# Attention layer: the null key's score taken from the scaled queries, not from folded columns of the query weights

## The chip, the cores and the metric

The kernel runs on the eight cores of one Trainium2 chip. Each core computes one of the eight batch entries with the same program. The time of a run is that of its slowest core, in microseconds (us). Three runs of the kernel before gave a median of 167.69 us (166.9 to 185.0).

## The reference

For each batch entry `x` is 512 rows of 512. The layer adds to `x` a causal attention with 16 heads of 64, whose keys and values are shared by all heads, and with one more key, the null key, whose score has a bias of its own:

```python
xn = ln(x, g_norm)                       # rows normalised
q = (xn @ Wq)                            # 16 heads of 64
k, v = split(xn @ Wkv)                   # 64 + 64, one pair for all heads
k, v = [null_k; k], [null_v; v]
q, k = l2norm(q) * q_scale, l2norm(k) * k_scale
sim = q k^T * 8 + [null_bias, h[i - j]]  # h: a three-layer net on the distance
attn = softmax(causal(mask(sim)))
return x + ln((attn @ v) @ Wout, g_out)
```

For one row and one head the score of the null key is therefore the scaled `q` times one fixed row of 64 numbers (`nk_row`: the normalised null key with both scales and the 8 in it), plus a bias.

## The kernel before, in words

All matrix products of float32 data are made of two parts, a high and a low one (`_hi`, `_lo`, rounded to fp32r), as three products: hi·hi, hi·lo, lo·hi. A high part is a copy on ScalarE (ACT) that rounds (`hi_...`); a low part is a subtraction on VectorE (DVE) or GpSimd (POOL) (`lo_...`).

The work has these stages. (1) The bias net: moments of a line (`line_net`, `scale_net`), the hidden product of 512x512 (`hidden_product`, `hidden_low`; its weights `w1` lie in halves of `wo_hi`, `wo_lo`, its inputs in `ot_hi`, `ot_lo`, its results in `pts`), its normalisation (`stats`, `mean`, `root_hidden`, `centre`), and a table (`turn_hidden`, `silu`, `table_product`, `finish_table`) that is written to memory and read back shifted as the bias of each head pair. (2) `x` is normalised and turned (`turn_x`, `hi_x`, `lo_x`). (3) Eight query tiles n = 0..7, for two halves c of the heads (eight heads each) and four tiles t of 128 rows: `project_q` (12 matmuls of 512 columns), `square_q` (ACT), `sum_q` (DVE), `root_q` (POOL: a power of -0.5), `scale_q` (DVE: `qf` = q times the root), `hi_q` (ACT), `lo_q`, `turn_q` (TensorE), `drain_q` (ACT). (4) Keys and values for all four row tiles: `keys_values` (48 matmuls), `square_k`, `take_kv`, `root_k`, `scale_k`, `copy_k`, `lo_k`, `turn_k`, `drain_k`, `flip_v`, `drain_v`. (5) Eight head pairs of 8 tiles: `scores` (TensorE) into one of three PSUM banks, `add_bias` (DVE: bias, then the minimum with the null score `nsn`), `exponent` (ACT), `turn` (transposes), `drain` (PSUM to SBUF, on ACT or DVE), `pv`; beside them on POOL `null_distance`, `denominator`, `spread`. (6) The output product (`out`), and the null value's share (`null_values`, `out_null`).

The null score before: on POOL `null_key_weights` (L1208) multiplies each of eight 128x512 blocks of `Wq` by `nk_row`; on DVE `null_weights` (L1454) sums each group of 64. That gives 16 columns, which stand ahead of the 128 columns of `Wkv` in `wkv_in` (`KV` = 144, L22). `hi_wkv` (L961) waits for all eight sums. `keys_values` (L688) then gives the unscaled null scores with the keys and values, `take_kv` (L1489) copies them to `nsr`, and `null_scores` (L1223) multiplies them by the root of the query tile and subtracts the bias.

The order of each engine's work is written out by hand in one list, `SCHEDULE` (L58), through which every engine goes and takes its own entries; the number behind a colon is the tile, and `@vector`, `@gpsimd` or `@scalar` says which engine does it. The order of DMA issues on SyncE's queue is in the code and not in the list. The four PSUM banks used ahead of the pairs are given out in the order in which the list names their uses (L130 to L146). Each engine works strictly in its order, and waits on semaphores.

Of the kernel before, what the change touches and what calls it, by code (L numbers as in the profile page):

```python
# [21 lines left out]
KV = H + 2 * DH  # L22
# [40 lines left out]
    fill_ones:0 scale_net:3 lo_hidden:0 normalise_x:0 add_b1:0 add_b1:1 add_b1:2 add_b1:3 null_key_weights:0 line_net:1 line_net:2
    hi_w1:0 line_net:3 hi_hidden:0 hi_hidden:1 hi_hidden:2 hi_wq:0 silu_net:0 silu_net:1 hi_hidden:3 silu_net:2 silu_net:3 hi_wq:1
    hi_w1:1 normalise_x:1 lo_hidden:1 lo_wq:0@vector normalise_x:2 normalise_x:3 lo_wq:1@vector lo_wq:2@gpsimd lo_hidden:2
    lo_w1:1@vector lo_hidden:3 lo_x:0 lo_x:1 null_weights:0 hidden_product:0 hidden_product:1 hidden_low:0 hidden_low:1 hidden_low:2
# [4 lines left out]
    hi_wq:7 place_null_value:2 project_q:0 project_q:1 lo_x:2 null_weights:1 lo_wq:3@vector stats:0 stats:1 mean:0 stats:2 mean:1
    mean:2 lo_x:3 stats:3 null_weights:2 mean:3 centre:0 centre:1 centre:2 centre:3 null_key_weights:5 null_key_weights:6
    null_key_weights:7 sum_q:0 null_weights:3 null_weights:4 null_weights:5 null_weights:6 sum_q:1 null_weights:7 turn_hidden:0
    turn_hidden:1 turn_hidden:2 turn_hidden:3 square_q:0 silu:0 silu:1 silu:2 silu:3 square_q:1 table_product:0 scale_q:0
    place_mask:0 scale_q:1 project_q:2 project_q:3 turn_q:0 keys_values:0 keys_values:1 turn_q:1 lo_wkv:0 sum_q:2 sum_q:3
    lo_wq:4@vector finish_table:0 root_q:0 root_q:1 scale_q:2 lo_wq:5@vector lo_wq:6@vector take_kv:0 scale_q:3 lo_q:0@gpsimd
    lo_q:1@gpsimd scale_k:0 lo_wo:0@vector lo_q:2@vector lo_k:0 lo_q:3@vector root_q:2 root_q:3 lo_wq:7@gpsimd hi_q:0 hi_wkv:0
    square_q:2 hi_q:1 place_null_value:3 square_q:3 hi_q:2 square_k:0 drain_q:0 hi_wo:1 square_k:1 hi_q:3 copy_k:0 square_q:4
    drain_q:1 project_q:4 project_q:5 turn_k:0 turn_q:2 turn_q:3 square_q:5 drain_k:0 sum_q:4 sum_q:5 lo_wo:1@vector scale_q:4
    root_k:0 null_scores:0 null_scores:1 root_q:4 root_q:5 null_scores:2 null_scores:3 lo_q:4@gpsimd root_q:6 first_pair:0 scale_q:5  # L80
    project_q:6 drain_q:2 drain_q:3 hi_q:4 drain_v:0 square_q:6 exponent:0 exponent:1 exponent:2 exponent:3 exponent:4
    null_distance:0 null_distance:1 flip_v:0 scores:0 scores:1 scores:2 scores:3 scores:4 null_values:0 scores:5 null_scores:4
    null_scores:5 null_scores:6 lo_q:5@gpsimd denominator:0 fill:2 denominator:1 add_bias:0 add_bias:1 sum_q:6 first_null_values:0
    add_bias:2 add_bias:3 add_bias:4 scale_q:6 add_bias:5 add_bias:6 add_bias:7 hi_q:5 exponent:5 exponent:6 drain_q:4 exponent:7
    hi_q:6 null_exponent:0 null_exponent:1 drain:0@vector drain:1@vector add_bias:8 sum_q:7 add_bias:9 invert:0 invert:1 add_bias:10
    add_bias:11 scores:6 turn:0 scores:7 turn:1 turn_q:4 square_q:7 project_q:7 scale_q:7 scores:8 turn:2 turn_q:5 turn:3 scores:9
# [1649 lines left out]
```

## Time and profile before

| what | value |
|---|---|
| median of three runs | 167.69 us |
| profiled execution, whole | 167.77 us |
| its span on core 0, the slowest | 165.5 us (other cores 163.6 to 164.9) |
| busy: TensorE, VectorE, ScalarE, GpSimd | 148.3, 118.2, 105.3, 80.6 us |
| first matmul of the hidden product, core 0 | 15.95 us |
| first projection of a query tile | 31.3 us |
| first scores | 64.9 us |
| last matmul | 159.9 us |

The span goes from the first to the last instruction on the slowest core. Line numbers (L...) are those of the kernel before. Where a group of a view says "idle before" or "waited for", the name behind the arrow is what ended the wait.

### The profile page before, as it was taken

The page shows a single profiled execution, that of the slowest core. Times are in us where ns is not written, and L with a number is a line of the kernel's source. Part 1 is how long each engine was busy: PE and PEld are TensorE (multiplying, and loading weights), DVE is VectorE, ACT ScalarE, POOL GpSimd, SP SyncE. Part 2 cuts the span into 40 slices and gives each one's busy share as a digit, 9 for nine tenths or more (in the row PEclk, how much of TensorE's full clock was granted, in tenths as well). Part 3 has the DMA queues.
Part 4 walks back from the last instruction along what each step waited for, and adds up shares of the span by engine and source line. Part 5 has one row for each costly group of instructions (what it writes and reads, how often), then busy time and mean ns, then how long its engine had stood idle before and what let it go on. Part 6 is the DMA issues. An engine that isn't in the chain of part 4 may idle for free.

```text
span 165.5 us, 3131 instructions; the slowest of 8 cores (163.6 to 165.5 us)
## 1 busy us (share of the span) xinstructions
PE 148.3 (90%) x921; PEld 105.2 (64%) x921; DVE 118.2 (71%) x323; ACT 105.3 (64%) x259; POOL 80.6 (49%) x154
## 2 busy tenths in 40 slices
PE   0537999998999999799999999999999999999970
PEld 0534788865789876376574657475656757588850
DVE  2787998999885995968787988665668673032693
ACT  0817948616437467999999899879879786340000
POOL 5044706999786448457632996505230524230311
PEclk9999999999999999999999999999999999999998
DMA  2999914500000651037091502743080000000032
GB/s 78 203 241 260 271 40 132 189 0 2 0 4 8 138 118 32 6 40 245 0 218 71 158 4 63 226 96 126 16 210 0 2 6 2 0 0 0 0 145 108
DMA packets 8770, 14.31 MB, mean 86 GB/s; under 512 B 1307, under 2 KB 2160, under 8 KB 8754
## 3 DMA queue, kind: packets, MB, share of 16 engines
q1 hardware_dynamic: 8710, 14.11, 31.6%
q8 instruction: 7, 0.11, 0.3%
q14 instruction: 9, 0.07, 0.2%
q10 hardware_dynamic: 44, 0.01, 0.0%
HBM read 12.11 MB, written 1.09 MB: 80 GB/s over the span
## 4 chain that ended last, share of the span: by engine, by line
PE 71%; ACT 6%; DMA 6%; POOL 5%; DVE 4%; issue 4%; SPq 2%; DVEq 0%; POOLq 0%; ACTq 0%
PE ps_o L809 12%; PE ps_pt L784 11%; PE ps_g L824 7%; PE ps_s L824 7%; DMA pr<-L_cond_w 6%; PE ps_s L774 5%; PE ps_s L775 4%; PE ps_s L728 4%; PE ps_g L728 3%; PE ps_o L728 3%; PE ps_g L697 3%; PE ps_pt L794 2%; PE ps_s L660 2%; PE ps_pt L660 2%; ACT pr L1048 1%
## 5 line engine op out<-in xcount | busy, mean ns | idle before, releaser
L1543 DVE CUSTOM_DVE_ANT_0 pr<-ps_s,tb,nsn 128x512 f32<-128x512 f32 (+1 forms) x64 | 33.2, 545 | 11.5 <-PE ps_s L775 10.5
L1048 ACT ACTIVATE pr<-pr,mn 128x512 f32<-128x512 f32 (+1 forms) x64 | 35.2, 552 | 1.2 <-DVE mn L1543 0.7
L784 PE MATMUL ps_pt<-ident,pr 128*128 128x128 f32 x160 | 22.9, 275 | 0.3 <-ACT pr L1048 0.2
L784 PEld LDWEIGHTS ps_pt<-ident,pr 128*128 128x128 f32 x160 | 18.0, 140 | 5.9 <-ACT pr L1048 2.5
L809 PE MATMUL ps_o<-pts,v 128*64 128x512 f32 (+3 forms) x128 | 21.2, 446 | 0.1
L774 PE MATMUL ps_s<-ka,qa 128*128 128x512 f16 (+1 forms) x64 | 18.6, 302 | 1.4 <-DVE mn L1543 1.3
L775 PE MATMUL ps_s<-kb,qb 65*128 65x512 f16 (+1 forms) x64 | 18.4, 300 | 0.0
L1061 ACT ACTIVATE pts<-ps_pt 128x512 f32<-128x512 f32 x23 | 13.3, 591 | 7.5 <-PE ps_pt L784 6.1
L1185 POOL TENSOR_TENSOR rq<-qssg,half 128x8 f32<-128x8 f32 x8 | 13.9, 1749 | 7.7 <-DVE qssg L1477 7.6
L809 PEld LDWEIGHTS ps_o<-pts,v 128*64 128x64 f32 x128 | 7.6, 136 | 9.9 <-issue 9.1
L1558 DVE COPY pts<-ps_pt 128x512 f32<-128x512 f32 x17 | 11.6, 688 | 3.1 <-PE ps_pt L784 1.8
L1238 POOL TENSOR_TENSOR dn<-nsn,mn 128x4 f32<-128x4 f32 x16 | 3.2, 199 | 20.6 <-DVE mn L1543 20.6
L1048 ACT ACTIVATION_READ_ACCUMULATOR pr<-pr,mn 128x1 f32 x64 | 12.1, 189 | 0.0
L774 PEld LDWEIGHTS ps_s<-ka,qa 128*128 128x128 f16 x64 | 6.2, 97 | 8.5 <-DVE mn L1543 3.6
L1566 DVE TENSOR_TENSOR of<-ps_o,rb 128x512 f32<-128x512 f32 x8 | 5.5, 688 | 7.7 <-ACT rb L1068 6.8
L1252 POOL COPY rrw<-rr 128x256 f32<-128x256 f32 x16 | 6.8, 425 | 8.0 <-DVE rr L1551 8.0
L1011 ACT ACTIVATE qn<-qf 128x512 f16<-128x512 f32 x8 | 5.0, 623 | 6.6 <-DVEq L1487 6.6
L775 PEld LDWEIGHTS ps_s<-kb,qb 65*128 65x128 f16 x64 | 6.3, 98 | 1.8
L473 POOL TENSOR_TENSOR qn<-qf,qn 128x512 f16<-128x512 f32 x6 | 7.0, 1173 | 0.5 <-ACT qn L1011 0.4
L485 POOL TENSOR_TENSOR xt_lo<-of,xt_hi 128x512 fp32r<-128x512 f32 x3 | 3.9, 1288 | 7.0 <-ACT xt_hi L1075 6.9
L468 POOL TENSOR_TENSOR wq_lo<-qa,wq_hi 128x512 fp32r<-128x512 f32 x2 | 2.6, 1293 | 7.8 <-ACT wq_hi L959 6.5
L1245 POOL TENSOR_TENSOR den<-rs,pn 128x4 f32<-128x4 f32 x16 | 3.2, 199 | 6.2 <-ACT pr L1048 4.2
(271 smaller groups left out, 399.9 us busy)
## 6 DMA issues: line engine op xcount, KB each, us to landing
tb<-bias_rows SPq DMA_DIRECT2D x8, 512.0 KB, 4.8
xs<-x SPq DMA_DIRECT2D x8, 256.0 KB, 4.6
qa<-L_cond_Wq SPq DMA_DIRECT2D x4, 512.0 KB, 14.2
xs<-L_cond_Wout SPq DMA_DIRECT2D x4, 512.0 KB, 5.5
pr<-L_cond_w SPq DMA_DIRECT2D x2, 512.0 KB, 10.4
qb<-qa SPq DMA_DIRECT2D x7, 128.0 KB, 2.2
out<-xs SPq DMA_DIRECT2D x3, 256.0 KB, 2.0
wkv_in<-L_cond_Wkv SPq DMA_DIRECT2D x1, 256.0 KB, 14.5
```

What stands on the lines that cost most here:

```text
L473: eng.tensor_tensor(qn[:, n % 2, :, DH:], qf[:, n % 2, :].rearrange("p (h d) -> p h d", h=HC), qn[:, n % 2, :, 0:DH], ALU.subtract).then_i ...
L728: mm = pe.matmul(bank[:], xt[:, k, r], w[:, k, cols], start=k == 0 and xt is xt_hi and w is wq_hi, stop=k == KC - 1 and xt is xt_lo)
L774: pe.matmul(o, qa[:, 2 * p + h, r], ka[:, N - S_N[t]:], start=True, stop=False)
L775: pe.matmul(o, qb[p % 2][:, h, r], kb[0:DH + 1, N - S_N[t]:], start=False, stop=True).then_inc(qk_ps, 1)
L784: mm = pe.transpose(ps_pt[n % 2][:, col + (t - b) * P:col + (t - b + 1) * P], pr[:, slot(p, h), S_AT[t] + (t - b) * P:S_AT[t] + (t - b + 1 ...
L809: mm = pe.matmul(ps_o[h * DH:(h + 1) * DH, b * P:N], v[:, b, :], pts[:, (GROUPS * p + g) % PSLOTS, col:col + (T - b) * P], start=b == 0, s ...
L824: pe.matmul(end_banks[t][:], o(q)[:, r], w[:, q, :], start=q == 0 and w is wo_hi and o is ot_hi, stop=False)
L1048: act.activation(e, e, ACT.Exp, bias=mn[:, s, t:t + 1], scale=-1.0, accum_out=rs[:, s, t:t + 1]).then_inc(exp_done, 1)
L1061: act.activation(pts[:, n % PSLOTS, :], ps_pt[m % 2][:], ACT.Copy).then_inc(pt_drained[m % 2], 1)
L1185: pool.tensor_tensor(dst, src, half[0:dst.shape[0], 0:width], ALU.pow).then_inc(ready, 1)
L1543: dve.tensor_tensor_reduce(pr[:, s, S_AT[t]:S_AT[t] + S_N[t]], ps_s[i % SBANKS][:, 0:S_N[t]], tb[p % 2][:, h, 0:S_N[t]], 1.0, nsn[:, t, 2 ...
L1558: dve.tensor_copy(pts[:, n % PSLOTS, :], ps_pt[m % 2][:]).then_inc(pt_drained[m % 2], 1)
```

## The change

Three things change. The eight blocks of `Wq` are no longer folded with the null key. Instead, once a query tile has been scaled, POOL multiplies `qf` by `nk_row` (`null_product`, into the tile `qsq` that held the squares) and DVE sums groups of 64 (`null_sum`); `null_scores` only subtracts the bias. `KV` becomes 128, and `hi_wkv` no longer waits for sums. The list is written anew from its first entry to its last. Waits follow: `square_q` of tile n waits for `null_sum` of n - 2 (before: `sum_q` of n - 2), `scale_q` for `null_product` of n - 2.

```diff
-KV = H + 2 * DH
+KV = 2 * DH
...
             def hi_wkv():
                 act.wait_ge(wkv_loaded, 16)
-                act.wait_ge(wn_made, 2 * KC)
...
             def square_q(n):
-                wait(act, qss_made, n - 1)
+                wait(act, nsq_made, n - 1)
...
-            def null_key_weights(n):
-                c, k = divmod(n, KC)
+            def null_product(n):
                 if n == 0:
                     drained(pool, "cs", 0)
-                pool.wait_ge(wq_loaded[n // 2], 16)
-                pool.tensor_tensor(prod[k].rearrange("p (c h d) -> p c h d", c=CH, h=HC)[:, c],
-                                   wq_in[:, c, k, :].rearrange("p (h d) -> p h d", h=HC),
+                pool.wait_ge(qf_made, n + 1)
+                pool.wait_ge(qss_made, n + 1)
+                pool.tensor_tensor(qsq[:, n % 2, :].rearrange("p (h d) -> p h d", h=HC),
+                                   qf[:, n % 2, :].rearrange("p (h d) -> p h d", h=HC),
                                    nk_row.unsqueeze(1).broadcast_to([P, HC, DH]), ALU.mult).then_inc(prod_made, 1)
...
             def null_scores(n):
-                pool.tensor_tensor(nsq[:, n % 2, :], nsr[:, t, heads], rq[:, n, :], ALU.mult).then_inc(nsq_made, 1)
                 pool.wait_ge(nsq_made, n + 1)
                 pool.tensor_tensor(nsn[:, t, heads], nsq[:, n % 2, :], nb_row[:, heads], ALU.subtract).then_inc(nsn_ready, 1)
...
-            def null_weights(n):
-                c, k = divmod(n, KC)
+            def null_sum(n):
                 dve.wait_ge(prod_made, n + 1)
-                dve.tensor_reduce(wkv_in[:, k, c * HC:(c + 1) * HC], prod[k].rearrange("p (c h d) -> p c h d", c=CH, h=HC)[:, c],
-                                  AX.X, ALU.add).then_inc(wn_made, 1)
+                wait(dve, nsn_ready, n - 1)
+                dve.tensor_reduce(nsq[:, n % 2, :], qsq[:, n % 2, :].rearrange("p (h d) -> p h d", h=HC), AX.X, ALU.add).then_inc(nsq_made, 1)
...
             def take_kv():
-                    dve.tensor_copy(nsr[:, 2 * j:2 * j + 2, :], kv[:, :, 0:H]).then_inc(nsr_ready, 1)
```

The lists up to the first pairs, as each engine meets its own entries (before, then after, cut to the entries that the steps below name):

```
before, TensorE  turn_ends cast_null turn_roots add_b1:0-3 hidden_product:0 ... project_q:0 project_q:1 turn_hidden:0-3 table_product
                 project_q:2 project_q:3 turn_q:0 keys_values:0 keys_values:1 turn_q:1 project_q:4 project_q:5 turn_k turn_q:2 turn_q:3
                 project_q:6 flip_v scores:0-4 null_values:0 scores:5 scores:6 turn:0 scores:7 turn:1 turn_q:4 project_q:7 scores:8
after, TensorE   add_b1:0-3 turn_roots cast_null hidden_product:0 hidden_product:1 turn_ends ... project_q:0 project_q:1 turn_hidden:0-3
                 project_q:2 table_product project_q:3 keys_values:0 turn_q:0 turn_q:1 keys_values:1 project_q:4 project_q:5 turn_k
                 turn_q:2 turn_q:3 null_values:0 project_q:6 scores:0 flip_v scores:1-6 turn_q:4 turn:0 turn:1 scores:7 scores:8 project_q:7

before, ScalarE  line_net:2 hi_w1:0 line_net:3 hi_hidden:0 ... drain_q:3 hi_q:4 drain_v square_q:6 exponent:0-4 first_null_values hi_q:5
after, ScalarE   line_net:1 hi_w1:0 hi_hidden:0 line_net:2 ... drain_q:3 first_null_values hi_q:4 drain_v square_q:6 exponent:0-1 hi_q:5

before, VectorE  lo_x:1 null_weights:0 lo_x:2 null_weights:1 lo_wq:3 stats:0 ... lo_x:3 stats:3 null_weights:2 mean:3 centre:0-3 sum_q:0
                 null_weights:3-6 sum_q:1 null_weights:7 scale_q:0 ... scale_q:5 add_bias:0
after, VectorE   lo_x:0 lo_wq:0 lo_x:1 lo_x:2 lo_hidden:3 lo_x:3 stats:0 ... centre:0-3 sum_q:0 ... scale_q:2 lo_wq:6 scale_q:3 lo_wq:7
                 take_kv lo_q:2 lo_q:3 null_sum:2 scale_k null_sum:3 lo_k sum_q:4 ... scale_q:5 null_sum:4 add_bias:0 ... add_bias:6
                 scale_q:6 add_bias:7 add_bias:8 drain:0 null_sum:5 invert:0 null_sum:6 drain:2 sum_q:7 add_bias:9

before, GpSimd   lo_wq:2 null_key_weights:1-4 root_hidden:0-2 ... null_key_weights:5-7 root_q:0 root_q:1 lo_q:0 lo_q:1
after, GpSimd    root_q:0 root_q:1 null_product:0 null_product:1 lo_q:0 null_scores:0 root_q:2 root_q:3 null_product:2 null_product:3
                 root_k null_scores:1 lo_wo:1 fill:2 root_q:4 null_scores:2 null_scores:3 root_q:5 null_product:4 lo_q:4 null_scores:4
                 root_q:6 lo_q:5 null_distance:0 null_product:5 null_product:6 null_distance:1 denominator:0 lo_q:6 denominator:1
```

Over the pairs the drains are shared out anew: of forty, ScalarE had 23 and VectorE 17; now 19 and 21.

## Rows read from the trace of the kernel before

**Rows 1.** The page's busy times and shares of the span, by engine.
```profile
PE 148.3 (90%) x921; PEld 105.2 (64%) x921; DVE 118.2 (71%) x323; ACT 105.3 (64%) x259; POOL 80.6 (49%) x154
```
**Rows 2.** The page's chain that ended last, by engine.
```profile
PE 71%; ACT 6%; DMA 6%; POOL 5%; DVE 4%; issue 4%; SPq 2%; DVEq 0%; POOLq 0%; ACTq 0%
```
**Rows 3.** Windows: stretch, length, busy (instructions) by engine, clock, DMA share, GB/s.
```profile
64.90:80.00 15.10, 13.98 (x99) 8.41 (x97) 11.23 (x36) 14.36 (x37) 9.42 (x19) 1.00 0.33 88
80.00:95.00 15.00, 14.64 (x119) 9.25 (x117) 12.44 (x40) 13.95 (x40) 7.44 (x18) 1.00 0.44 122
95.00:110.00 15.00, 14.72 (x101) 8.77 (x99) 11.49 (x39) 13.90 (x45) 8.95 (x20) 1.00 0.30 85
...
125.00:140.00 15.00, 15.00 (x105) 10.30 (x101) 9.61 (x32) 11.71 (x40) 4.68 (x16) 1.00 0.01 3
```
**Rows 4.** Pieces of the chain: start, length, engine, tile, line.
```profile
3.62 9.97 DMA pr<-L_cond_w
13.62 1.06 ACT wo_hi L939
14.68 0.70 ACT pts L906
```
**Rows 5.** TensorE's waits from 31.3 to 64.9 us: total, times, longest.
```profile
PE ps_s L674 <- DVE pts L1420: 0.5, 1, 0.5
PE ps_o L728 <- DVEq L1452: 0.3, 1, 0.3
PE ps_g L685 <- ACT pr L945: 0.2, 1, 0.2
```
**Rows 6.** TensorE's waits on core 4, one of them.
```profile
PE ps_o L728 <- DVEq L1452: 1.3, 1, 1.3
```
**Rows 7.** Groups by shape: a product (POOL) and a sum (DVE).
```profile
L1214 POOL TENSOR_TENSOR rb<-qa,cast_rows 128x512 f32<-128x512 f32 x2 | 2.6, 1287 | 0.0
...
L1458 DVE TENSOR_REDUCE wkv_in<-of 128x8 f32<-128x512 f32 x2 | 1.4, 678 | 0.1
```
**Rows 8.** TensorE's timeline: start, length, line, tiles.
```profile
12.84 1.22 PE L627 MATMUL ps_s<-b_parts,ones_r 2*128 2x512 f32 x2
13.86 1.05 PE L627 MATMUL ps_pt<-b_parts,ones_r 2*128 2x512 f32 x2
...
64.46 0.59 PE L705 MATMUL ps_s<-vst,flip 128*128 128x256 f32 x2
...
67.66 1.06 PE L753 MATMUL ps_g<-xs,nv_blk 128*32 128x512 f32 x8
```
**Rows 9.** More pieces of the chain: keys and values, fp32 transposes.
```profile
48.02 5.37 PE ps_g L697 x48
...
91.11 0.88 PE ps_pt L784 x8
```
**Rows 10.** ScalarE's timeline around the first exponentials.
```profile
65.98 1.28 ACT L1048 ACT_TABLE_LOAD   x1
67.27 0.72 ACT L1048 ACTIVATE pr<-pr,mn 128x512 f32<-128x512 f32 x1
...
70.17 0.57 ACT L1032 ACTIVATE nv_sum<-ps_g 128x512 f32<-128x512 f32 x1
```
**Rows 11.** ScalarE's drains of turned probabilities, whole span.
```profile
L1061 ACT ACTIVATE pts<-ps_pt 128x512 f32<-128x512 f32 x23 | 13.3, 591 | 7.5 <-PE ps_pt L784 6.1
```
**Rows 12.** Timelines of VectorE and GpSimd, 67 to 76 us.
```profile
74.87 0.75 DVE L1543 CUSTOM_DVE_ANT_0 pr<-ps_s,tb,nsn 128x512 f32<-128x512 f32 x1 [1.76 <-PE ps_s L775]
...
67.95 1.64 POOL L1185 TENSOR_TENSOR rq<-qssg,half 128x8 f32<-128x8 f32 x1 [2.12 <-DVE qssg L1477]
...
71.99 0.20 POOL L1238 TENSOR_TENSOR dn<-nsn,mn 128x4 f32<-128x4 f32 x1 [2.24 <-DVE mn L1543]
...
73.46 1.16 POOL L473 TENSOR_TENSOR qn<-qf,qn 128x512 f16<-128x512 f32 x1
```
**Rows 13.** VectorE's low parts of Wq: shortest, median, longest (ns).
```profile
L468 DVE TENSOR_TENSOR wq_lo<-qa,wq_hi x3: 679/680/1161, 21.1 to 29.6; 128x512 fp32r<-128x512 f32 x3
```

More of the change, by code:

```diff
@@ L63 @@
[L63 to L66, printed above, removed]
@@ L71 @@
[L71 to L74, printed above, removed]
@@ L75 @@
[L75 to L86, printed above, removed]
@@ new lines @@
+    turn_hidden:2 turn_hidden:3 hi_wkv:0 square_q:0 square_q:1 root_q:0 root_q:1 project_q:2 table_product:0 place_null_value:1
+    hi_wo:0 silu:0 silu:1 silu:2 silu:3 project_q:3 null_product:0 null_product:1 lo_wo:0@vector lo_wkv:0 scale_q:0 scale_q:1
+    finish_table:0 null_sum:0 null_sum:1 sum_q:2 sum_q:3 hi_q:0 hi_q:1 square_q:2 square_q:3 lo_q:0@gpsimd lo_q:1@vector scale_q:2
+    lo_wq:6@vector keys_values:0 drain_q:0 hi_wq:7 hi_q:2 hi_q:3 turn_q:0 turn_q:1 keys_values:1 project_q:4 project_q:5 scale_q:3
@@ new lines @@
+    lo_wq:7@vector null_scores:0 root_q:2 root_q:3 null_product:2 null_product:3 root_k:0 null_scores:1 square_k:0 square_k:1
+    hi_wo:1 place_null_value:2 place_null_value:3 drain_q:1 take_kv:0 lo_q:2@vector lo_q:3@vector null_sum:2 scale_k:0 null_sum:3
+    lo_wo:1@gpsimd lo_k:0 sum_q:4 sum_q:5 copy_k:0 square_q:4 square_q:5 drain_k:0 turn_k:0 turn_q:2 turn_q:3 null_values:0 fill:2
+    root_q:4 null_scores:2 null_scores:3 root_q:5 scale_q:4 first_pair:0 scale_q:5 drain_q:2 drain_q:3 project_q:6 null_product:4
@@ new lines @@
+    lo_q:4@gpsimd null_scores:4 first_null_values:0 hi_q:4 drain_v:0 square_q:6 null_sum:4 add_bias:0 add_bias:1 scores:0 flip_v:0
+    scores:1 scores:2 scores:3 exponent:0 exponent:1 hi_q:5 exponent:2 exponent:3 sum_q:6 add_bias:2 add_bias:3 add_bias:4
+    add_bias:5 add_bias:6 scores:4 scores:5 scores:6 turn_q:4 turn:0 turn:1 scores:7 scores:8 root_q:6 lo_q:5@gpsimd null_distance:0
+    scale_q:6 project_q:7 drain_q:4 exponent:4 hi_q:6 null_exponent:0 exponent:5 exponent:6 exponent:7 exponent:8 null_product:5
@@ new lines @@
+    null_product:6 null_distance:1 denominator:0 lo_q:6@gpsimd denominator:1 null_scores:5 spread:0 root_q:7 null_scores:6
+    square_q:7 null_exponent:1 turn:2 add_bias:7 add_bias:8 drain:0@vector drain:1@scalar null_sum:5 invert:0 null_sum:6 drain_q:5
+    turn_q:5 scores:9 scores:10 turn:3 turn:4 scores:11 scores:12 scores:13 pv:0 drain:2@vector drain:3@scalar sum_q:7 add_bias:9
+    add_bias:10 add_bias:11 invert:1 add_bias:12 scale_q:7 scores:14 scores:15 turn:5 pv:1 turn:6 scores:16 exponent:9 exponent:10
@@ new lines @@
+    exponent:11 exponent:12 hi_wo:2 exponent:13 spread:1 null_product:7 null_distance:2 turn_q:6 scores:17 pv:2 scores:18 scores:19
+    lo_wo:2@gpsimd null_distance:3 null_distance:4 lo_q:7@gpsimd denominator:2 spread:2 denominator:3 drain:4@vector drain:5
+    drain:6@scalar hi_q:7 add_bias:13 add_bias:14 add_bias:15 null_sum:7 add_bias:16 add_bias:17 turn:7 turn:8 scores:20 scores:21
+    scores:22 turn:9 turn_q:7 turn:10 add_bias:18 add_bias:19 exponent:14 exponent:15 scale_out:0 drain:7@vector drain:8@vector
@@ L377, in build @@
         rk_ready = sem("rk_ready")
-        nsr_ready = sem("nsr_ready")
         khi_made = sem("khi_made")
```

122 lines of the change are left out of this document (58 added, 64 removed).

## The prediction

> **What bounds the kernel.** I read the busy times first, then the chain, then the windows, then the waits. TensorE is busy for 148.3 of 165.5 us, the others for 118.2 or less [rows 1], and 71% of the chain that ends last is TensorE's [rows 2]. So an edit counts if it takes work from TensorE or shortens a wait of it. The windows show where it has waits [rows 3]. From 125 on it has none, and stays full to its last matmul. From 64.9 to 110, in the first pairs, it is busy for 43.3 of 45.1 us and ScalarE for 42.2: two engines are nearly full, and what comes late on either costs time. Ends of matmuls are modelled, so gaps below some 0.2 us don't show, and the real slack of TensorE there is 1.8 us or more. At the front the chain runs through one transfer: the first half of the hidden layer's weights lands at 13.6, ScalarE rounds it (1.06), does a line of the bias net (0.70) and then the first input of the product [rows 4]; TensorE starts at 15.95. From 31.3 to the scores at 64.9 TensorE waits 0.5 ahead of `turn_hidden`, 0.3 in `project_q:0` and 0.2 in the table [rows 5]; on core 4 the second of these is 1.3 [rows 6].
>
> **What goes and what comes back.** Eight products on GpSimd (1.29 each, 10.3 us) and eight sums on VectorE (0.68 each, 5.4 us) go from the front [rows 7]. Eight of the same shapes come back, fed by `qf` in place of `Wq`: the same prices, 10.3 and 5.4 us. No engine has less to do; the place changes. Five tiles come back ahead of the first `add_bias`, three after it.
>
> *Front, VectorE.* Three sums (2.0 us) stood ahead of the last `centre`; the 0.5 wait of `turn_hidden` is shorter than that and goes. The 0.3 wait is for `lo_x:3`, which stood behind sums and a stretched `lo_wq`; it goes as well. Late next is the hidden product itself. I take -0.8 (bounds 0, and -1.3 as on core 4). That keys and values no longer wait for the sums buys nothing alone: in the new order they stand behind `project_q:3`, which hides the old wait too.
>
> *Start.* `hi_hidden:0` follows `hi_w1:0` directly, and the line (0.70) comes after it: -0.7. Against this `add_b1` moves ahead of `turn_roots`, and its four matmuls take 2.05 us (12.84 to some 14.9) [rows 8]. On a core whose weights land early this is the longer way, worth up to +1.0; on the slowest core, which sets the time, the transfer ends last. I take -0.7, bounds -1.0 and +1.0.
>
> *Keys and values.* 48 matmuls of 144 columns take 5.37 us, 0.112 each; fp32 transposes of 128 columns take 0.110 each (8 in 0.88) [rows 9]. If time goes with columns, 16 fewer give -0.6; if the load of the 128x128 weights sets the pace, 0. The nearest row is the transposes, so -0.1. The Trainium skill speaks to this term: "TensorE: Matmul & The Clock Gate", section LDWEIGHTS, has a weight load last as many ns as it has columns, divided by 1.2, which makes 107 ns an estimate of the floor and the gain 0.2 us. Its section "Back-to-back issue gap" gives some 81 ns for a matmul of 128 columns with its load; by that the term would be -1.5 us. No row here is as fast as that with fp32 weights.
>
> *Order at the first scores.* `null_values:0` (1.0 us from its start to the next matmul) ran after `scores:4`, where TensorE waits for VectorE anyway [rows 8]. Now it stands ahead of `project_q:6`, where nothing waits: +1.0. `flip_v` moves behind `scores:0`, whose two matmuls take 0.43: +0.4. `drain_v` waits for `flip_v`, and behind it on ScalarE stand `square_q:6`, the table load (1.28) and all exponentials [rows 10]. So of -1.6 only -0.2 reaches the first exponential, some 67.1 instead of 67.27. The copy of the null values (0.57) leaves the full stretch, for it now falls into ScalarE's wait for `flip_v`: -0.6. Of the drains (0.59 each [rows 11]) ScalarE has four fewer in all, but only one of them in the first four pairs (7 in place of 8): -0.6. In the other pairs TensorE sets the pace and the shift costs or saves nothing; what covers the four drains more on VectorE is its idle time of 9.9 us from 64.9 to 110 [rows 3].
>
> *Added in the full stretch.* Tiles 5 to 7 put 3.9 us on GpSimd and 2.0 on VectorE, while three small products go. From 64.9 to 80 they are busy for 9.4 and 11.2 of 15.1 us [rows 3]. VectorE stood idle for 1.8 us until `project_q:7` had passed, GpSimd for 2.1 and 2.2 [rows 12]; into these gaps the new work falls. I take 0; with the cover gone it is +2.0 to +3.9.
>
> *Moved waits.* `square_q` of tile n now waits for `null_sum` of n - 2, a product and a sum (2.0 us) later than for `sum_q`. Behind `square_q:2` on ScalarE stand `square_q:3`, `drain_q:0` and `hi_q:2`; TensorE meanwhile has `keys_values:0` (2.7 us), so nothing is paid while that lasts. On SyncE's queue no issue moves. Its waits for the tables end earlier, as `finish_table` does; the bias tiles come sooner and had room.
>
> **Sum.** -0.2 at the first exponential, -0.6 and -0.6 on ScalarE, behind which TensorE follows: -1.4 against the profiled 167.77 (span 165.5 and 2.3 around it), 166.4. The median shown, 167.69, lies 0.1 lower, which is below what I can place. So **166.4 us**; alone, this case spans 165.0 to 167.8.
>
> **Rivals.**
> *The full stretch closes up (faster).* The slack between 64.9 and 110 is not fixed by any row: ScalarE is idle for 2.9 of 45.1 us. If the new order keeps it fed, 2.9 go on top: 163.5. For it: ScalarE's drains in later pairs fall as well, and exponentials are cut into smaller groups among its other work. Against: the same number of handovers between the same three PSUM banks stays.
>
> *The front gain is lost to the shared port (no change).* Beside a POOL product a VectorE subtraction of two tiles took 1.16 instead of 0.68 us [rows 13]. `null_product:2` and `:3` now run beside `lo_q:2`, `lo_q:3`, `lo_wq:6` and `lo_wq:7`, which stand ahead of `lo_k`, and `turn_k` waits for that: up to 4 x 0.48 = 1.9 us. With that, -1.4 becomes +0.5: 168.3. "GPSIMD Engine Reference", Key points, in the Trainium skill has the two engines share their SBUF interface when VectorE reads two tiles; by that every such pair pays, and the trace agrees with its 1.16 against 0.68.
>
> *GpSimd becomes the bound at the first pairs (slower).* `null_sum:5` and `:6` stand ahead of `sum_q:7` and `add_bias:9` on VectorE. On GpSimd their products stand behind `root_q:6` (1.64) and `lo_q:5` (1.16), and ahead of `denominator:0` and `lo_q:6`. If `null_product:6` ends after `add_bias:8` and `drain:0`, VectorE stands, then the scores, then both full engines. The price is at most two products and two sums, 3.9 us, on top of 167.8: 171.7. For it: 2.8 us of other GpSimd work come first. Against: 4.4 us of idle time are there, more than these products need.
>
> **How the numbers follow.** The forecast has 0.50, the port 0.18, the closing up 0.22, GpSimd 0.10. A change of 2% (3.4 us) is about what a measurement of this kernel can tell from no change. Only the closing up is faster than that (0.22), only the last slower (0.10); the other two are within (0.68). The range takes in both central cases with their bounds and most of the closing up: 163.3 to 169.5. It leaves out the slow case and a little of the fast one.
>
> **What would show it.** Right: no wait ahead of `turn_hidden`; keys and values at 0.11 us each; the first scores about 1 us earlier, but the first exponential within 0.5 us of 67.3; GpSimd busy for about 12.7 us in the first 15 us of pairs. Wrong at the front: a later first hidden product, or a TensorE wait ahead of `turn_k` above 0.5 us. Wrong in the pairs: VectorE idle ahead of `null_sum:5` or `:6` with GpSimd as releaser, or a stretch from the first scores to the end that differs by more than 1.5 us from 100.6.

## The result and the profile after

The changed kernel is a little slower: 168.99 us (median of 13 runs), against 167.67 for the kernel before on the same chip. The ratio is 1.009, with a 95% interval of 1.006 to 1.012. Forecast was 166.4, a gain of 0.8%. The value lies in the range given, but the sign is the other one. Of one kernel below (the one with four idle products) all runs but one were disturbed, with some cores at a granted clock of 0.81 from 74 us on; it is read from the four other cores of each of its two profiles and from that one run.

First the page of the changed kernel: the line of busy TensorE, the TensorE clock in 40 slices of the span, and the chain that ended last, by engine.

```profile
PE 152.1 (91%) x921; PEld 107.7 (64%) x921; DVE 120.9 (72%) x326; ACT 104.3 (62%) x255; POOL 80.7 (48%) x145
...
PEclk9999999999999999659999999999999999999996
...
PE 84%; DVE 6%; ACT 3%; issue 2%; DMA 2%; SPq 1%; POOLq 0%; DVEq 0%; POOL 0%
```

TensorE has the same 921 matmuls as before [rows 1] and is busy for 3.8 us more. The reason stands one line below: two slices of the clock, from 67 to 75 us, read 6 and 5. In the kernel before that line is all nines up to its last digit. TensorE's share of the chain rose from 71% [rows 2] to 84%. Next, three rows of the view of the cores (span and mean granted clock).

```profile
core 5: 163.2 us, clock 0.993
core 6: 167.0 us, clock 0.970
...
die 0 (median of its cores): 166.5 us, clock 0.975
```

One core of eight ran 163.2 us, faster than any core in the profile of the kernel before (163.6 to 165.5); the other seven took 165.8 to 167.0, with the same program. The windows of the slowest core, core 6, show where they part (stretch, length, busy time and instructions of PE, PEld, DVE, ACT, POOL, then the granted clock, DMA share and GB/s).

```profile
64.00:66.00 2.00, 1.57 (x8) 0.34 (x6) 1.97 (x7) 1.97 (x3) 0.20 (x1) 1.00 0.03 8
66.00:68.00 2.00, 0.95 (x12) 0.75 (x12) 1.64 (x8) 1.99 (x6) 1.64 (x1) 1.00 0.02 4
68.00:70.00 2.00, 1.17 (x10) 1.00 (x8) 1.50 (x5) 1.92 (x6) 1.79 (x3) 0.56 0.00 0
70.00:72.00 2.00, 2.00 (x10) 1.57 (x9) 0.36 (x2) 1.96 (x7) 2.00 (x3) 0.50 0.00 0
72.00:74.00 2.00, 2.00 (x6) 1.55 (x5) 1.61 (x4) 1.77 (x7) 1.41 (x3) 0.50 0.29 66
74.00:76.00 2.00, 2.00 (x8) 1.60 (x7) 1.00 (x3) 0.01 (x1) 0.00 (x0) 0.73 0.72 127
```

From 68.2 to 75.1 the granted clock is 0.5, which is the lower of its two levels (1.2 instead of 2.4 GHz). Core 5 reads 1.00 in each of these windows. What TensorE did just before is in its timeline on core 6 (start, length, line, tiles, shape; in brackets the wait ahead and its releaser):

```profile
65.41 0.39 PE L769 MATMUL ps_s<-ka,qa 128*128 128x512 f16 x1 [0.25 <-DVE mn L1532]
...
67.06 0.34 PE L769 MATMUL ps_s<-ka,qa 128*128 128x384 f16 x1 [1.05 <-DVE mn L1532]
...
69.06 1.97 PE L779 MATMUL ps_pt<-ident,pr 128*128 128x128 f32 x8 [0.83 <-ACT pr L1041]
...
72.75 0.63 PE L723 MATMUL ps_g<-wq_hi,xt_lo 128*128 128x512 f32 x1
```

The three waits stand ahead of `scores:4`, `scores:5` and `turn:0`; together 2.13 us. In the kernel before, `null_values:0` stood behind `scores:4` [rows 8] and filled the second one; in the new order it stands ahead of `project_q:6`. What is left of waits in the kernel before, on core 0, ahead of `scores:3`, `scores:4` and `turn:0`:

```profile
66.59 0.23 PE L774 MATMUL ps_s<-ka,qa 128*128 128x128 f16 x1 [0.55 <-DVE mn L1543]
67.13 0.39 PE L774 MATMUL ps_s<-ka,qa 128*128 128x512 f16 x1 [0.25 <-DVE mn L1543]
...
69.61 0.66 PE L784 MATMUL ps_pt<-ident,pr 128*128 128x128 f32 x4 [0.23 <-ACT pr L1048]
```

Behind the waits, the same instructions of the changed kernel take 1.6 to 1.8 times as long on core 6 as on core 5. On core 5, one row each of `turn:0`/`turn:1` and of `project_q:7`:

```profile
67.90 1.09 PE L779 MATMUL ps_pt<-ident,pr 128*128 128x128 f32 x8 [0.84 <-ACT pr L1041]
...
69.84 0.40 PE L723 MATMUL ps_g<-wq_hi,xt_lo 128*128 128x512 f32 x1
```

Core 6 is 1.16 us behind core 5 at `turn:0` (69.06 against 67.90) and 3.96 behind at `turn:2` (76.14 against 72.18). So the fall of the clock costs some 2.8 us there, and to the end nothing of it comes back: from `scores:0` to the start of the last `out_null` core 5 takes 95.7 us, the seven others 98.4 to 98.6. The wait ahead of `turn:0` cannot have begun the fall on every core: on core 2 the clock is down from 66.9 on, and that wait opens at 67.5.

From this come the theories. **Theory 1**: the holes in TensorE's work at the first scores let its clock fall, and the fall is the whole loss. **Rival 2**: the null score's new work on GpSimd and VectorE in the first pairs is the loss. **Rival 3**: the clock falls for another reason, in what follows `turn:0`.

### The profile page after: what moved, and what is told of

Read it like the earlier page. It is cut to its first block, busy times and chain, and to the rows that moved or that the text cites. A ratio compares the mean times of both kernels' runs of the same rounds, so it can differ in the third digit from the quotient of the medians.

```text
span 167.0 us, 3148 instructions; the slowest of 8 cores (163.2 to 167.0 us)
## 1 busy us (share of the span) xinstructions
PE 152.1 (91%) x921; PEld 107.7 (64%) x921; DVE 120.9 (72%) x326; ACT 104.3 (62%) x255; POOL 80.7 (48%) x145
## 3 DMA queue, kind: packets, MB, share of 16 engines
HBM read 12.11 MB, written 1.09 MB: 79 GB/s over the span
## 4 chain that ended last, share of the span: by engine, by line
PE 84%; DVE 6%; ACT 3%; issue 2%; DMA 2%; SPq 1%; POOLq 0%; DVEq 0%; POOL 0%
PE ps_o L804 12%; PE ps_pt L779 11%; PE ps_g L723 8%; PE ps_g L819 7%; PE ps_s L819 7%; PE ps_o L723 5%; PE ps_s L769 5%; PE ps_s L770 4%; PE ps_s L655 3%; PE ps_g L692 3%; PE ps_pt L655 3%; PE ps_pt L789 2%; DMA xs<-x 2%; PE ps_s L723 2%; PE ps_s L661 1%
## 5 line engine op out<-in xcount | busy, mean ns | idle before, releaser
L1532 DVE CUSTOM_DVE_ANT_0 pr<-ps_s,tb,nsn 128x512 f32<-128x512 f32 (+1 forms) x64 | 33.0, 547 | 10.4 <-PE ps_s L770 9.6
L779 PE MATMUL ps_pt<-ident,pr 128*128 128x128 f32 x160 | 23.7, 283 | 1.4 <-ACT pr L1041 0.8
L779 PEld LDWEIGHTS ps_pt<-ident,pr 128*128 128x128 f32 x160 | 18.5, 145 | 7.0 <-ACT pr L1041 3.2
L804 PE MATMUL ps_o<-pts,v 128*64 128x512 f32 (+3 forms) x128 | 21.3, 447 | 0.0
L1547 DVE COPY pts<-ps_pt 128x512 f32<-128x512 f32 x21 | 14.2, 686 | 7.5 <-PE ps_pt L779 3.8
L1178 POOL TENSOR_TENSOR rq<-qssg,half 128x8 f32<-128x8 f32 x8 | 14.4, 1811 | 3.9 <-DVE qssg L1466 3.9
L1054 ACT ACTIVATE pts<-ps_pt 128x512 f32<-128x512 f32 x19 | 11.1, 589 | 1.7 <-PE ps_pt L779 1.4
L1207 POOL TENSOR_TENSOR qsq<-qf,cast_rows 128x512 f32<-128x512 f32 x8 | 10.6, 1340 | 0.6 <-DVEq L1477 0.6
L463 POOL TENSOR_TENSOR wq_lo<-qa,wq_hi 128x512 fp32r<-128x512 f32 x4 | 5.4, 1362 | 9.4 <-DVE wq_lo L463 9.3
L1061 ACT ACTIVATE rb<-ps_pt 128x512 f32<-128x512 f32 x8 | 4.7, 584 | 6.2 <-PE ps_pt L789 6.2
L475 POOL TENSOR_TENSOR wo_lo<-xs,wo_hi 128x1024 fp32r<-128x1024 f32 x3 | 7.6, 2538 | 1.5 <-ACT wo_hi L964 1.5
L723 PE MATMUL ps_g<-wq_hi,xt_hi 128*128 128x512 f32 x16 | 7.5, 471 | 0.0
```

The costliest lines, as they stand in the source:

```text
L723: mm = pe.matmul(bank[:], xt[:, k, r], w[:, k, cols], start=k == 0 and xt is xt_hi and w is wq_hi, stop=k == KC - 1 and xt is xt_lo)
L779: mm = pe.transpose(ps_pt[n % 2][:, col + (t - b) * P:col + (t - b + 1) * P], pr[:, slot(p, h), S_AT[t] + (t - b) * P:S_AT[t] + (t - b + 1 ...
L804: mm = pe.matmul(ps_o[h * DH:(h + 1) * DH, b * P:N], v[:, b, :], pts[:, (GROUPS * p + g) % PSLOTS, col:col + (T - b) * P], start=b == 0, s ...
L1054: act.activation(pts[:, n % PSLOTS, :], ps_pt[m % 2][:], ACT.Copy).then_inc(pt_drained[m % 2], 1)
L1178: pool.tensor_tensor(dst, src, half[0:dst.shape[0], 0:width], ALU.pow).then_inc(ready, 1)
L1207: pool.tensor_tensor(qsq[:, n % 2, :].rearrange("p (h d) -> p h d", h=HC), qf[:, n % 2, :].rearrange("p (h d) -> p h d", h=HC), nk_row.uns ...
```

## The experiments

The table gives, for each kernel's profiled execution, the cores of eight with a granted clock of 0.5 between 62 and 80 us, and the time from `scores:0` to the start of the last `out_null` of a core without and with the fall, read from the trace. Each ratio is to runs of the kernel before in the same series, whose medians are 167.3 to 167.7.

| kernel | time, us | ratio to before (95%) | cores with fall | without | with |
|---|---|---|---|---|---|
| before | 167.3 to 167.7 | 1 | 0 | 95.0 | - |
| after | 168.99 | 1.009 (1.006 to 1.012) | 7 | 95.7 | 98.4 to 98.6 |
| fill_both | 165.89 | 0.992 (0.990 to 0.994) | 0 | 95.7 to 95.8 | - |
| fill_first, fill_first_b | 166.25 (one run) | - | 0 | 95.7 to 95.8 | - |
| fill_second | 167.08 | 0.998 (0.996 to 1.000) | 5 | 95.7 to 95.8 | 96.9 to 97.0 |
| nv_back | 167.58 | 1.002 (0.999 to 1.005) | 2 | 96.9 to 97.0 | 98.4 |
| before_hole | 168.85 | 1.012 (1.008 to 1.015) | 4 | 95.0 | 96.0 to 96.5 |
| real_fill | 167.94 | 1.006 (1.003 to 1.009) | 7 | 96.3 | 97.4 to 97.7 |
| real_early | 168.36 | 1.008 (1.006 to 1.011) | 7 | 96.8 | 97.9 to 98.1 |
| fill_light | 166.66 | 0.996 (0.992 to 0.999) | 0 | 95.7 to 96.0 | - |
| flip_back | 165.91 | 0.992 (0.989 to 0.995) | 0 | 95.2 to 95.3 | - |
| early_only | 166.82 | 0.996 (0.994 to 0.998) | 6 | 94.8 to 94.9 | 96.3 to 96.4 |
| fill_early | 165.14 | 0.987 (0.986 to 0.989) | 0 | 94.9 | - |

### Idle products in the holes (fill_both)

```diff
- scores:4 scores:5 scores:6 turn_q:4 turn:0
+ scores:4 keep_busy:4 scores:5 scores:6 turn_q:4 keep_busy:3 turn:0
+ def keep_busy(n):  # n times
+     pe.matmul(ps_pt[1][:], ident16[:], ka[:], start=True, stop=True)
```

> The changed kernel with seven products of 128x512 into a bank that nobody reads at that point: four on TensorE between scores:4 and scores:5 (where it waits 1.05 us for VectorE) and three between turn_q:4 and turn:0 (where it waits 0.83 us for ScalarE). They compute nothing that is used. Theory 1 (the holes ahead of scores:5 and turn:0 come before the fall of the granted clock to half for 6.8 us on seven cores, and that fall is the loss): the clock stays at 1.0 from 62 to 80 us on all cores, turn:0 takes about 1.1 us and not 1.97, project_q:7 2.8 us and not 4.2, the longest span falls by 2.5 to 3 us from 167.0 to some 164.2, the time to 165.8 to 166.6, which is 0.988 to 0.994 of the kernel before. Rival 2 (GpSimd's products and VectorE's sums in the first pairs are the loss): the clock may change but the time stays within 0.5 us of 169.0. Rival 3 (the clock falls for another reason, such as what follows turn:0): the fall stays where it is, 169 to 170.

TensorE's timeline on core 0, the idle products (L881) and what follows each of the two groups:

```profile
64.66 1.03 PE L881 MATMUL ps_pt<-ka,ident 128*128 128x512 f16 x4
65.87 0.34 PE L771 MATMUL ps_s<-ka,qa 128*128 128x384 f16 x1 [0.19 <-DVE mn L1537]
...
66.88 0.81 PE L881 MATMUL ps_pt<-ka,ident 128*128 128x512 f16 x3
67.87 1.09 PE L781 MATMUL ps_pt<-ident,pr 128*128 128x128 f32 x8 [0.18 <-ACT pr L1046]
```

The waits are down to 0.19 and 0.18, the transposes take 1.09 again, and the clock reads 1.00 on all cores. The time is 165.89, and 0.992 / 1.009 puts it 1.7% under the changed kernel: some 3 us for seven matmuls that compute nothing. VectorE and GpSimd do exactly what they did, so rival 2 falls as the cause of the loss; and what follows `turn:0` is unchanged as well, so rival 3 falls.

### One hole filled at a time (fill_first, fill_second)

> Only the four idle products between scores:4 and scores:5; the hole of 0.83 us ahead of turn:0 stays. Theory 1, if the larger hole decides: no fall, 165.8 to 166.8. If both holes are needed to be closed: the fall appears on some or all cores, 167.5 to 169. Rival 2: about 169.0 either way.

> Only the three idle products between turn_q:4 and turn:0; the holes of 0.25 and 1.05 us ahead of scores:4 and scores:5 stay. Theory 1, if the larger hole decides: the fall stays on most cores, 168 to 169.2. If the two holes only act together: no fall, 165.8 to 166.8. Rival 2: about 169.0 either way.

> The same kernel as the one with only the four idle products between scores:4 and scores:5, run again, since the first series of it lay in disturbed runs. Theory 1 with the larger hole deciding: no fall to half the clock from 62 to 80 us, though the hole of 0.83 us ahead of turn:0 stays; 165.8 to 166.5. If the hole ahead of turn:0 is enough: the fall, 167 to 169.

With the four products behind `scores:4` alone, the hole of 0.82 us ahead of `turn:0` stays, and the granted clock is 1.00 there on every core of both profiles; the one run that can be compared took 166.25. `fill_first_b`, core 0:

```profile
67.89 1.09 PE L780 MATMUL ps_pt<-ident,pr 128*128 128x128 f32 x8 [0.82 <-ACT pr L1045]
```

With the three products ahead of `turn:0` alone (`fill_second`), core 0 reads:

```profile
64.00:66.00 2.00, 0.75 (x3) 0.24 (x4) 1.60 (x9) 1.99 (x4) 0.97 (x1) 0.94 0.01 4
66.00:68.00 2.00, 2.00 (x13) 1.46 (x12) 1.87 (x9) 1.80 (x8) 1.66 (x2) 0.50 0.00 0
68.00:70.00 2.00, 2.00 (x12) 1.33 (x11) 0.51 (x1) 1.87 (x4) 2.00 (x4) 0.70 0.00 0
```

The clock falls at 65.8, at the end of the hole ahead of `scores:5`, and is back at 69.2, on five cores. A core with this fall takes 97.0 us from its first scores to the last `out_null` instead of 95.7. So without the hole ahead of `scores:5` there is no fall, and with it alone there is a shorter one than with both: 3.4 us in place of 6.8, 1.3 us lost in place of 2.8. The larger hole decides, as theory 1 had it; that the other one only lengthens the fall had not been expected, and the 167.08 lies between the two cases foretold (165.8 to 166.8, and 168 to 169.2).

### The filler put back (nv_back)

```diff
- null_values:0 project_q:6 ... scores:4 scores:5
+ project_q:6 ... scores:4 null_values:0 scores:5
- first_null_values:0 hi_q:4 ... exponent:3 drain_q:4
+ hi_q:4 ... exponent:3 first_null_values:0 drain_q:4
```

> The changed kernel with null_values:0 (eight products, 1.06 us of real work) put back between scores:4 and scores:5, where the kernel before has it, and its copy on ScalarE put behind exponent:3; the two PSUM banks are given out as before the move. Nothing idle is added. Theory 1: no fall of the clock, and scores:0 starts about 1.0 us earlier (61 to 62 us) since TensorE has that much less ahead of project_q:6; the hole ahead of scores:5 is gone. Time 165.2 to 166.4, 0.985 to 0.992 of the kernel before. Rival 2: the exponentials of the first pair come no earlier, 168.5 to 169.2. A variant of theory 1 in which the hole of 0.8 us ahead of turn:0 is enough for the fall gives 168 to 169.

Expected were 165.2 to 166.4, measured 167.58. Two rows of TensorE's timeline on core 0 say why, `scores:0` and `turn_q:4`:

```profile
61.96 0.38 PE L771 MATMUL ps_s<-ka,qa 128*128 128x512 f16 x1 [0.41 <-issue]
...
68.70 0.62 PE L740 MATMUL ps_g<-ident,qn 128*128 128x128 f16 x8 [1.70 <-ACT nv_sum L1027]
```

Without `null_values:0` ahead of it, `project_q:6` ends earlier, but then `scores:0` waits for VectorE's copy of `qb` (60.35 to 61.86) and comes nearly as late as in the changed kernel, 17.9 us after the first `keys_values` instead of 18.1. And I had made a new hole: `turn_q:4` has the bank of `null_values:0`, whose drain now stands behind four exponentials on ScalarE. `turn:0` comes 7.2 us after `scores:0` instead of 6.1, and two cores still fall. The hole ahead of `scores:5` is filled there, so this one hole of 1.70 us, with the small ones of 0.41, 0.22 and 0.25 ahead of `scores:0`, `scores:3` and `scores:4`, is enough.

### The hole made in the kernel before (before_hole)

```diff
- project_q:6 ... scores:4 null_values:0 scores:5      # SCHEDULE of the kernel before
+ null_values:0 project_q:6 ... scores:4 scores:5
```

> The kernel before with one thing changed: null_values:0 stands ahead of project_q:6, as in the changed kernel, and not between scores:4 and scores:5; its two PSUM banks are as they were. Theory 1 (a hole in TensorE's work at the first scores lets its clock fall): the hole ahead of scores:5 opens to about 1.1 us beside the 0.55 and 0.25 us ahead of scores:3 and scores:4, and the granted clock falls to half for 3 to 7 us from about 67 us on most cores, where the kernel before has no fall; the time rises by 1.5 to 4 us, to 168.8 to 171, of which up to 1.0 us is scores:0 starting later. Rival 2 (the loss comes of GpSimd's and VectorE's work on the null score, which this kernel does not have): no fall, and at most the 1.0 us by which scores:0 starts later, 167 to 168.3.

This kernel has the folded columns of `Wq` and none of the new work, so rival 2 forbids the fall. TensorE's timeline on core 5, `scores:5` and the first transposes:

```profile
69.23 0.50 PE L777 MATMUL ps_s<-ka,qa 128*128 128x384 f16 x1 [0.68 <-DVE mn L1546]
...
70.43 1.11 PE L787 MATMUL ps_pt<-ident,pr 128*128 128x128 f32 x4
```

And a window of the same core, its granted clock third from the end:

```profile
70.00:72.00 2.00, 2.00 (x12) 1.51 (x10) 1.38 (x6) 2.00 (x6) 0.56 (x2) 0.50 0.00 0
```

The hole is 0.68 us and not the 1.1 expected. The four transposes of `turn:0` take 1.11 instead of 0.66, and the fall shows on four cores, fewer than the "most" expected, where the kernel before has none. On the cores whose clock holds the wait ahead of `turn:0` is 0.48 us instead of 0.23. A core with the fall takes 1.0 to 1.4 us longer from its first scores on. Besides, the filler's own time shows in this kernel: `scores:0` comes 18.4 us after the first `keys_values` instead of 17.1. The whole time rises by 1.5 us, less than the two together. Why it is less is not shown: in each of the four runs the slowest core, or one level with it, has the lower mean clock of a fall (0.982 or 0.983). One move of one filler thus makes the kernel before as slow as the changed one.

### Real work in the holes (real_fill, real_early)

```diff
+ early_q: the first 5 of the 12 products of project_q:7, behind scores:4
- turn_q:4 turn:0 turn:1 ... project_q:7
+ project_q:7 (7 products) turn:0 turn:1 turn_q:4                    # real_fill
+ turn:0 turn:1 scores:7 scores:8 project_q:7 (7) turn_q:4           # real_early
+ act.activation(table_load[:], half[:, 0:1], ACT.Exp)  # behind hi_q:4, real_early
```

> The changed kernel with real work in the two holes: project_q:7 (twelve products of 0.23 us) takes its bank right after null_values:0, five of its products stand between scores:4 and scores:5 and seven between scores:6 and turn:0; turn_q:4 goes behind turn:1, and on ScalarE null_exponent:0 and exponent:5 stand ahead of drain_q:4 and hi_q:6. Theory 1: the clock holds on all cores as with the idle products, and the 1.9 us that those spent are saved further on, as project_q:7 is out of the full stretch: 164 to 165, 0.980 to 0.987 of the kernel before. If the first pairs hang on ScalarE and not on TensorE: the clock holds and the time is that of the idle products, 165.5 to 166.3. Rival 3 (the fall comes of what follows turn:0): the fall stays, 168 and above.

> As the kernel with project_q:7 in the hole, with ScalarE's table for the exponential loaded in its idle time ahead of drain_v by one small exponential behind hi_q:4, so that the first exponential starts some 1.3 us earlier; with the hole ahead of turn:0 so shortened, five products of project_q:7 stand between scores:4 and scores:5 and seven behind scores:8, with turn_q:4 behind them. Theory 1: the hole ahead of turn:0 is 0.3 us or less, no fall of the clock; if the table load set turn:0, turn:0 starts 1.0 to 1.3 us earlier (66.6 to 67.6 us) and the time is 163.3 to 164.6. If VectorE sets turn:0 the load was hidden: 164.3 to 165.3.

Both missed. The holes ahead of `scores:5` and `turn:0` are closed (`real_early` keeps 0.29 us ahead of `turn:0`), and the clock reads 1.00 up to 72 us. But the 2.8 us of `project_q:7` are now gone from their place between `turn:1` and `turn:2`, and TensorE stands there until ScalarE has the exponentials for `turn:2`. `real_fill`, core 0, TensorE, `turn:2` and the transposes behind it:

```profile
72.89 0.66 PE L786 MATMUL ps_pt<-ident,pr 128*128 128x128 f32 x4 [2.26 <-ACT pr L1050]
...
74.75 1.94 PE L786 MATMUL ps_pt<-ident,pr 128*128 128x128 f32 x8
```

`turn:2` starts 10.6 us behind `scores:0`; with the idle products (`fill_both`, core 0) it starts 10.4 behind, without a wait. So in `real_fill` the exponentials are hardly later, and the hole is the empty place of `project_q:7`. In `real_early` they are later too: `drain_q:4` waits 1.36 us for `turn_q:4` (core 4), and `turn:2` starts 11.2 us behind `scores:0`, after a hole of 2.31.

The hole moved, to 70.6 on core 0, and the fall moved with it: on seven cores, beginning between 72.1 (core 6) and 74.3 (core 0). That speaks for theory 1 once more, since the clock follows the hole and not a place in the program. For the kernel it says that work taken from further on only moves the hole if its old place then stands empty.

### The null score's work made light (fill_light)

```diff
  # fill_both, and for n >= 5:
- pool.tensor_tensor(qsq ..., qf ..., nk_row ..., ALU.mult)      # 1.34 us
+ pool.tensor_copy(qsq[:, n % 2, 0:1], qf[:, n % 2, 0:1])
- dve.tensor_reduce(nsq[:, n % 2, :], qsq ..., AX.X, ALU.add)     # 0.68 us
+ dve.tensor_copy(nsq[:, n % 2, :], qss[:, n % 2, :])
```

> The changed kernel with the seven idle products, and the null key's scores of the query tiles 5, 6 and 7 left out: GpSimd's product of 1.34 us and VectorE's sum of 0.68 us of these three are cut to one and eight elements. With the clock held, this prices the null score's work in the first pairs, which the prediction costed at nothing. If it is covered: within 0.3 us of the 165.9 of the kernel with the products, 165.6 to 166.2. If GpSimd is in the way there: 1.3 us (one product) to 4.0 us (three) less, 162 to 164.6. If VectorE alone: up to three sums, 2.0 us, 163.9 to 165.3.

Nothing is won: 0.996 (0.992 to 0.999) against 0.992 (0.990 to 0.994) with the full work, and 95.7 to 96.0 us from the first scores to the last `out_null` against 95.7 to 95.8. The 166.66 even lies above the 165.6 to 166.2 expected, and why is not shown; but a gain, as the two other cases have it, is not there. The 3.9 us on GpSimd and 2.0 on VectorE are covered.

### The place of flip_v, and the table load (flip_back, early_only, fill_early)

```diff
- scores:0 flip_v:0 scores:1
+ flip_v:0 scores:0 scores:1             # flip_back, on fill_both
+ act.activation(table_load[:], half[:, 0:1], ACT.Exp)  # early_only, fill_early: behind hi_q:4
+ scores:4 keep_busy:4 scores:5          # fill_early
```

> The changed kernel with the seven idle products, and flip_v put back ahead of scores:0. The prediction charged 0.4 us to the first exponential for flip_v's place. If that is right and the first exponential sets the first pair: drain_v and square_q:6 come 0.4 us earlier against scores:0, scores:0 itself 0.4 us later or not at all (it waits for VectorE's copy of qb with 0.3 us to spare), the first exponential 0.2 to 0.4 us earlier, and the time 165.4 to 165.8. If the place of flip_v is free: 165.8 to 166.3, the time with the idle products.

> The changed kernel with the early table load alone, no idle products: the hole ahead of turn:0 closes, those of 0.25 and 1.05 us ahead of scores:4 and scores:5 stay. Theory 1, by the kernel with the three idle products alone, where the same holes stayed: the clock falls to half for about 3.4 us on some of the cores (five of eight there), and the time is 0.5 to 1.5 us above that of the early load with the idle products, 165.8 to 167.0. Rival (the fall needs the hole ahead of turn:0): no fall, 164.7 to 165.6.

> The changed kernel with only the four idle products between scores:4 and scores:5, and ScalarE's exponential table loaded by one small exponential behind hi_q:4, where ScalarE is idle for 2.0 us. The kernel with project_q:7 in the hole showed this load bringing turn:0 from 6.2 to 5.2 us behind scores:0, so the hole of 0.83 us ahead of turn:0 closes by itself. Theory 1: no fall of the clock; turn:0 5.2 us behind scores:0; the time 164.7 to 165.4 if the first pair's 1.0 us is kept to the end, 165.4 to 166.2 if the full stretch takes it back.

`flip_back` takes 165.91: the place of `flip_v` is free. The first exponential comes 21.3 us behind the first `keys_values` on core 0, with the idle products alone 21.4. `drain_v` comes earlier against `scores:0`, but then `square_q:6` waits 0.28 us for `null_sum:4`, and `scores:0` stands 0.4 us later.

`fill_early`, core 2, ScalarE's timeline: the table load in the idle time and the first exponential.

```profile
61.50 1.28 ACT L1132 ACT_TABLE_LOAD   x1
...
64.29 0.72 ACT L1046 ACTIVATE pr<-pr,mn 128x512 f32<-128x512 f32 x1
```

TensorE's on the same core, `scores:0`, `scores:5` and `turn:0`:

```profile
62.39 0.39 PE L771 MATMUL ps_s<-ka,qa 128*128 128x512 f16 x1
...
66.53 0.34 PE L771 MATMUL ps_s<-ka,qa 128*128 128x384 f16 x1 [0.21 <-DVE mn L1539]
...
67.55 1.09 PE L781 MATMUL ps_pt<-ident,pr 128*128 128x128 f32 x8
```

The first exponential starts 1.9 us behind `scores:0` (62.39) instead of 3.3 (66.20 against 62.94 in the changed kernel), and `turn:0` follows without a wait. 165.14 us, 0.987 (0.986 to 0.989): 1.3% under the kernel before and 2.1% under the changed one, by the quotient of the ratios, and the fastest kernel here. `early_only` has the same early load with the hole ahead of `scores:5` left open (1.05 us): the clock falls on six cores and the time is 166.82.

## Why the prediction was wrong, point by point

**The step that failed** stands under "Order at the first scores": `null_values:0` "ran after `scores:4`, where TensorE waits for VectorE anyway. Now it stands ahead of `project_q:6`, where nothing waits: +1.0." The move was priced as time in its new place alone, and the hole left in the old place as free, since TensorE's wait there was taken to be VectorE's matter. With that hole (1.05 us) and the next one (0.83), the clock falls to half for 6.8 us, +2.8 us on the slowest core; filling the first alone keeps the clock up (`fill_first`), filling the second alone does not (`fill_second`). No term and no rival held that. The rows could only raise the question: the kernel before keeps its clock at 1.00 through this stretch [rows 3], with TensorE busy for 13.98 of 15.10 us, and what it would do with less was not asked.

The Trainium skill bears on it: "TensorE: Matmul & The Clock Gate", section "A second HAM failure mode: psum-queue depth-cycling", has a kernel whose TensorE stops briefly between groups of matmuls while it goes round its PSUM banks, and whose clock moves between its levels for that. The traces agree: the holes of 0.25 and 1.05 us are waits for a score bank to be read, and 0.5 follows. What it is worth here, 2.8 us for the long fall and 1.0 to 1.5 for the short one, is from the table above.

**The rest of the sum.** With the clock held (fill_both) the slowest span is 164.0 against 165.5, -1.5, and the forecast was -1.4. But it is not right by its terms; two errors cancel. Read on the slowest core of each profile, core 0 before and core 6 after:

| | before | after | difference | forecast |
|---|---|---|---|---|
| first hidden product | 15.95 | 14.31 | -1.6 | -0.7 |
| `turn_hidden` | 38.17 | 36.25 | -1.9 | -1.5 |
| `scores:0` | 64.9 | 62.9 | -2.0 | about -1 |
| first exponential | 67.27 | 66.20 | -1.1 | -0.2 |
| first exponential to the end, clock held | 98.27 | 98.14 (core 5) | -0.1 | -1.2 |

*Start.* Earlier by more than forecast, and not for the reason given. TensorE's timeline, `add_b1` and the first hidden product:

```profile
9.76 1.22 PE L622 MATMUL ps_s<-b_parts,ones_r 2*128 2x512 f32 x2 [1.04 <-DVE b_parts L1343]
...
14.31 1.22 PE L655 MATMUL ps_s<-wo_hi,ot_hi 128*128 128x512 f32 x2 [0.67 <-ACT ot_hi L906]
```

The weights had landed early in this execution (ScalarE rounds them from 10.6 on), and the product waited 0.67 for its input, with `add_b1` and `turn_roots` on the way to it: the longer way that the prediction named for such a core. What ends last on the slowest core differs between executions; in that of `nv_back` it is a transfer of `x`, and the product starts at 16.16. The +1.0 allowed for such cores does not show: seven cores before round their weights from 10.1 to 11.5 on and start the product at 13.5 to 15.5, and all eight after start it at 13.6 to 14.3.

*Front, VectorE.* Right in its waits: those of 0.5 and 0.3 are gone. But of the start's 1.6 us some 0.5 is lost again on the way, which no term had, so that the gain at `turn_hidden` is 1.9: from the first hidden product to there TensorE is busy for 21.94 us instead of 21.40. Of this, 0.15 is `turn_ends`, which the new order puts there. The rest fits with the pace of the first products: a pair takes 1.05 us or a little more until about 20.5 us in the changed kernel and 21.2 in the kernel before, and 0.63 behind that, so that an earlier start puts more of them into the slow time. Core 6 after:

```profile
19.09 1.05 PE L655 MATMUL ps_pt<-wo_hi,ot_hi 128*128 128x512 f32 x2
...
20.65 0.63 PE L655 MATMUL ps_pt<-wo_lo,ot_hi 128*128 128x512 f32 x2
```

*Keys and values.* Right: two groups of 24 take 2.63 and 2.69 us, together 5.32 against 5.37 [rows 9], -0.05 for the -0.1 taken.

```profile
44.97 2.63 PE ps_g L692 x24
47.59 0.91 PE ps_pt L738 x16
48.50 2.69 PE ps_g L692 x24
```

That is 0.111 each with 128 columns and 0.112 with 144, so the time does not go with the columns. The weight loads, of one size in both kernels, run without a break (PEld is busy for 2.40 of 2.40 us from 45.1 on), which fits the other case of the prediction, that they set the pace. Of the two estimates from the Trainium skill ("TensorE: Matmul & The Clock Gate") the trace agrees with the one of section "LDWEIGHTS", 107 ns; the 81 ns of section "Back-to-back issue gap" are not reached with these fp32 weights.

*`flip_v` behind `scores:0`, +0.4.* Mis-sized: 0.1, since `square_q:6` waits for `null_sum:4` otherwise (flip_back).

*ScalarE's two terms, -0.6 and -0.6.* Not there: from the first exponential to the end core 5, whose clock held, takes 98.1 us, against 98.3 before. Whether ScalarE's drains and the copy were off the path, or something else took the 1.1 us, no run tells apart.

*Added work at 0.* Right (fill_light). VectorE on core 5 shows no wait ahead of `null_sum:5` and `:6`:

```profile
71.11 0.68 DVE L1448 TENSOR_REDUCE nsq<-qsq 128x8 f32<-128x512 f32 x1
71.71 0.17 DVE L1540 RECIPROCAL rr<-den 128x4 f32<-128x4 f32 x1
71.79 0.66 DVE L1448 TENSOR_REDUCE nsq<-qsq 128x8 f32<-128x512 f32 x1
```

GpSimd was busy for 10.9 of the first 15 us of core 5's pairs, not the 12.7 foretold; `null_product:7` (1.28) starts only at 77.3, behind those 15 us.

**The rivals.** The full stretch did not close up: 95.7 instead of 95.0 us with the clock held. The shared port hardly came into play, because the two engines seldom met: on core 6 `lo_q:2` and `lo_q:3` run at 52.5 and 53.3, after both products have ended, and of the others only `lo_wq:7` runs for long beside one. It takes 749 ns instead of 691, and that product, `null_product:3`, 1.73 us instead of 1.28; `turn_k` did not wait. GpSimd did not become the bound. The sign that did speak was the last one of the list: the stretch from the first scores to the end is 104.1 us on core 6, 3.5 off the 100.6, where 1.5 was the limit.

## What to carry to other kernels

A filler on TensorE in a place where it waits for another engine did more here than use time up: it kept the clock. When an order is changed, list for the old and the new order the holes on TensorE in each stretch, not only their sum, and where a filler leaves such a hole (1.05 us here, and 0.68 in `before_hole`, beside smaller ones), take a fall of the clock as a rival with a price of its own. Put real work there if its old place does not become a hole and no engine waits for it, or else an idle matmul. Look at the clock's row and the spans of the cores before any other row of a changed kernel: in 12 of the 13 runs of this one the slowest core is one with a mean clock of 0.97 or 0.98, while in 11 of these at least one other core reads 0.99.
